# Second attention of a two-layer cross-attention kernel: keys and values of a batch projected in one product of 512 columns

## The chip, the cores and the metric

The program runs on one core of a Trainium2 chip. Its time is the device time of one execution in microseconds (us). Before the change the median of three runs is 2076.61 us (2076.38 to 2080.72). The engines are named as in the profile: PE (TensorE), with PEld for its weight loads, DVE (VectorE), ACT (ScalarE), POOL (GpSimd) and SP, which issues most DMAs.

## The reference, cut to what matters

The network takes 16 batches of 56 text tokens through two layers. Each layer is a cross-attention to 1500 context tokens of 128 features, followed by a feed-forward network (a mixture of 32 experts in the second). The change is in the second layer's attention alone. It has 16 heads of 16 features. Per batch it computes

```python
k, v = ctx @ Wk + bk, ctx @ Wv + bv          # the last 16 context tokens: Wkv_dca, bkv_dca
k = layer_norm_per_head(k)                   # over the 16 features of a head
p_main, p_extra = softmax(q @ k_main.T / 4), softmax(q @ k_extra.T / 4)
o = p_main @ v_main + p_extra @ v_extra
```

in float32. The 16 extra tokens have weights, norms and a softmax of their own; the kernel keeps them as the first 16 of its 1500 context rows.

## The kernel before, in words

`attend_heads` (L1035) runs the second attention. The 16 heads of a batch are split into two **groups** of 8 heads (128 features), so there are 32 groups. The 1500 keys are twelve **tiles** of 125; three **chunks** of 500 keys serve as units for norms and scores.

A preparation block (L1071 to L1118) loads the weights, takes the mean over each head out of the key weights and biases on DVE, and splits the biases into bf16 parts. The main block then runs all engines side by side, each with its own list of instructions in a fixed order, joined by semaphores. The list is written as **rounds** t = 0 to 35 of twelve **steps** j = 0 to 11. In round t an engine works on group t (key transposes, scores), on group t-1 (last score chunk, exponentials), on group t-2 (transposes of the probabilities, weighted sums), and projects keys and values for groups t+1 and t+2.

- **Projection** (`project`, L1281): PE multiplies one tile of the raw context (F32) by 256 columns of one group's weights [keys, values], then adds the key bias with a bf16 product of 128 columns. Two tiles make a pair that fills the one PSUM bank `kv_ps`; ACT copies it to SBUF (`keep`, L1404), and only then may PE write the bank again. A step with such a pair is a **slot**; each round has six (`PROJECT`, L1051). Tile 0 holds the extra tokens, whose 16 rows are overwritten by a further product (L1292).
- **Norms**: POOL squares a chunk of keys (L1195), DVE sums the squares per head (L1480), and after the third chunk DVE begins an inverse root (L1484) that POOL finishes in eleven small steps (`norms`, L1200). POOL multiplies the three chunks (`normalise`, L1216). This runs once for each group, at step 8 of the round before the group's own.
- **Key turn** (`turn_keys`, L1303): PE transposes the normalised keys of a chunk at steps 1, 5 and 9; ACT applies scale and bias. Key turns and transposed probabilities (`turn`, L1328) share two PSUM banks in turn: the key turn of step 5 takes the bank that DVE's copy of step 4 (L1528) has emptied.
- **Scores** (`scores`, L1315) run at steps 4, 8 and 0 of the next round; DVE negates and copies them (L1499); ACT takes the exponentials (L1435) at steps 4 to 10 of the next round; `weigh` (L1351) sums values.

Round 0 is preceded by the projection of group 0 and of half of group 1. Every four rounds are one pass of a hardware loop (`bodies`, L1157), with the first four and the last eight rounds written out.

Of the kernel before, what the change touches and what calls it, by code (L numbers as in the profile page):

```python
# [10 lines left out]
ALU = mybir.AluOpType  # L11
# [1023 lines left out]
def attend_heads(nc, ctxT_in, wkv, bk, affine_in, pair_mask_in, pair_sel_in, ident_in, qT):  # L1035
# [8 lines left out]
    GROUPS = 4  # L1044
    PAIRS = NKT // 2
# [3 lines left out]
    PAIR = (2, 3, 4, 5, 0, 1)  # L1049
    TILE = (4, 5, 6, 7, 8, 9, 10, 11, 1, 2, 3, 0)  # L1050
    PROJECT = {2: (1, 3), 3: (1, 4), 5: (1, 5), 6: (2, 0), 9: (2, 1), 11: (2, 2)}  # L1051
    AHEAD = 3
    with ExitStack() as ctx:
        sc = Scope(nc, ctx, "a1")
        ident = sc.sb("ident", [128, 128])
        w = sc.sb("w", [DC, 2, 2, 2 * WG])
        bias_rows = sc.sb("bias_rows", [96, 2, 2, WG], BF16)
# [3 lines left out]
        pair_sel = sc.sb("pair_sel", [TT, 2 * HD1])  # L1061
        consts = sc.sb("consts", [128, 4])
        rawT = [sc.sb(f"rawT{p}", [DC, SK]) for p in range(2)]
        ctx_loaded, kv_made = [sc.sem(f"ctx_ld{p}") for p in range(2)], sc.sem("kv_made")

        def load(sp, b, p):

            wait(sp, kv_made, 2 * PAIRS * (b - 1))
            sp.dma_start(rawT[p][:, :], ctxT_in[bass.ds(b, 1)].rearrange("b c k -> c (b k)")).then_inc(ctx_loaded[p], 16)

        with ExitStack() as prep:  # L1071
            pc = Scope(nc, prep, "w1")
            bias = pc.sb("bias", [96, 2, 2, WG])
            part = pc.sb("part", [96, 2, 2, WG], BF16)
            mean = pc.sb("mean", [128, 4, GH])
            bmean = pc.sb("bmean", [96, 4, GH])
# [5 lines left out]
            def _(sp):  # L1082
                load(sp, 0, 0)
                sp.dma_start(w[:, :, :, :], wkv).then_inc(loaded, 16)
# [17 lines left out]

            @block.vector
            def _(dve):
# [4 lines left out]
                for m, x, n in ((mean, w, 128), (bmean, bias, 96)):  # L1109
                    keys = x[:, :, :, 0:WG].rearrange("p a b (h e) -> p (a b) h e", e=HD1)  # L1110
# [3 lines left out]
                                              .broadcast_to([n, 4, GH, HD1]), ALU.subtract))  # L1114
                for row in (0, 32, 64):
                    ch.link(dve.tensor_copy(part[:, :, :, :], bias[:, :, :, :]))
                    ch.done(dve.tensor_copy(bias_rows[row:row + 1], part[row:row + 1]))
                    ch.link(dve.tensor_tensor(bias[:, :, :, :], bias[:, :, :, :], part[:, :, :, :], ALU.subtract))  # L1118

        kv = [sc.sb(f"kv{p}", [KT, NKT, 2 * WG]) for p in range(GROUPS)]  # L1120
        k_sq = [sc.sb(f"k_sq{p}", [KT, 4, WG]) for p in range(2)]
        k_full = [sc.sb(f"k_full{p}", [WG, SK]) for p in range(2)]
        var, k_r, t1, t2 = (sc.sb(n, [KT, NKT * GH]) for n in ("var", "k_r", "n1", "n2"))
# [31 lines left out]
        NORM_STEPS = 10  # L1155

        def bodies(eng, start, body):  # L1157

            start()
            body(0, lambda k: k >= 0)  # L1160
            with eng.Fori(1, B // 2 - 1) as i:
                body(i, lambda k: True)
            body(B // 2 - 1, lambda k: k < GROUPS)
            body(B // 2, lambda k: k < 0)
# [915 lines left out]
```

## Time and profile before

| | |
|---|---|
| median of three runs | 2076.61 us |
| the profiled execution | 2069.96 us, its span 2068.2 us |
| second attention in it | 926.7 us (first load) to 1734 us |
| projection begins | 941.5 us |
| first key turn of group 0, 2, 31 | 969.5, 1010.7, 1689.0 us |
| busy over the span | PE 1816, DVE 1378, ACT 1024, POOL 886 us |

All times of rows are from the start of the span. The granted clock (PEclk) is given as a share of full speed: 1.00 is 2.4 GHz, 0.50 is 1.2 GHz. A PE matmul's duration includes the time through the array, so what a product costs in a dense stretch is the distance to the next one's start. The profile shows an F32 product as two instructions.

### The profile page before, as it was taken

What the parts mean: (1) busy time and instruction counts of PE and PEld (TensorE: products, weight loads), DVE (VectorE), ACT (ScalarE), POOL (GpSimd) and SP (SyncE); (2) the same over time, 40 slices, a digit from 0 to 9 for tenths busy, and PEclk for the clock granted to TensorE, in tenths of its full rate; (3) what the DMA queues carried; (4) which work ended last, traced back from release to release, by engine and by line L of the source; (5) the groups of instructions that cost most, each with busy time, mean ns of one, the idle gap of its engine ahead of it and who ended that gap; (6) DMA issues with size and microseconds to landing.
All of it is one profiled execution on the core that took longest, in us unless ns stands there. A gap on an engine that the chain in (4) does not pass through costs nothing. (4 is left out here: it accounts for less than half of the span.)

```text
span 2068.2 us, 39641 instructions
## 1 busy us (share of the span) xinstructions
PE 1816.0 (88%) x13612; PEld 1502.0 (73%) x13612; DVE 1378.1 (67%) x3579; ACT 1023.8 (50%) x1677; POOL 885.8 (43%) x930
## 2 busy tenths in 40 slices
PE   6699999999999967946799999999999986499998
PEld 6578888888888857844566666666666664399997
DVE  2287898888888736452566666665666665588887
ACT  3345555555555532301566666666666662144343
POOL 2165564565465000002554455544455440166664
PEclk9899999999999988975999999999999998699999
DMA  4423323222322161011000000000000001133331
GB/s 148 148 60 96 86 60 91 81 69 67 104 69 60 27 227 61 1 46 38 16 17 17 17 16 16 17 16 21 27 17 16 1 2 51 41 112 114 101 115 60
DMA packets 77200, 121.47 MB, mean 59 GB/s; under 512 B 9684, under 2 KB 57204, under 8 KB 76568
## 3 DMA queue, kind: packets, MB, share of 16 engines
q1 hardware_dynamic: 72472, 112.39, 18.0%
q10 hardware_dynamic: 4608, 7.34, 1.0%
q8 instruction: 92, 1.51, 0.3%
q14 instruction: 28, 0.23, 0.0%
HBM read 103.02 MB, written 16.69 MB: 58 GB/s over the span
## 5 line engine op out<-in xcount | busy, mean ns | idle before, releaser
L517 ACT CAST a_pT_hi<-a_t 125x512 fp32r<-125x512 f32 x336 | 175.3, 595 | 279.8 <-PE a_t L466 279.8
L1288 PE MATMUL a_kv_ps<-a_w,a_rawT 128*125 128x256 f32 x768 | 243.7, 422 | 40.6 <-ACT a_kv L1408 24.8
L1499 DVE TENSOR_SCALAR_CACHE_REDUCE a_probs<-a_s 112x500 f32<-112x500 f32 (+1 forms) x384 | 247.4, 664 | 41.0 <-PE a_s L1324 41.0
L1347 PEld LDWEIGHTS a_t<-a_ident,a_probs 112*125 112x125 f32 x1536 | 198.0, 189 | 102.3 <-issue 79.5
L1347 PE MATMUL a_t<-a_ident,a_probs 112*125 112x112 f32 x1536 | 255.4, 290 | 16.1 <-issue 9.3
L565 DVE CUSTOM_DVE_ANT_0 a_probs<-a_s,cx_mask_add 128x500 f32<-128x500 f32 x336 | 218.0, 677 | 48.0 <-issue 47.9
L1528 DVE COPY a_pT<-a_t 125x448 f32<-125x448 f32 x192 | 119.6, 623 | 162.7 <-PE a_t L1347 162.5
L578 DVE TENSOR_TENSOR a_pT_lo<-a_t,a_pT_hi 125x512 fp32r<-125x512 f32 x336 | 210.8, 682 | 11.1 <-ACT a_pT_hi L517 11.1
L1435 ACT ACTIVATE a_probs<-a_probs,a_row_min 112x1484 f32<-112x1484 f32 x128 | 196.3, 1533 | 3.3 <-DVE a_row_min L1522 3.2
L1408 ACT COPY a_kv<-a_kv_ps 125x512 f32<-125x512 f32 x192 | 112.5, 586 | 157.2 <-PE a_kv_ps L1289 155.8
L539 ACT ACTIVATE a_probs<-a_probs,a_row_min 128x1500 f32<-128x1500 f32 x112 | 175.5, 1567 | 27.8 <-DVE a_row_min L570 27.8
L1195 POOL TENSOR_TENSOR a_k_sq<-a_kv 125x512 f32<-125x512 f32 x96 | 100.0, 1041 | 199.9 <-ACT a_kv L1408 199.8
L1288 PEld LDWEIGHTS a_kv_ps<-a_w,a_rawT 128*125 128x125 f32 x768 | 118.9, 196 | 80.4 <-ACT a_kv L1408 34.8
L466 PEld LDWEIGHTS a_t<-a_ident,a_probs 128*125 128x125 f32 x1344 | 163.4, 187 | 12.1 <-ACT a_probs L539 3.9
L147 PE MATMUL a_o_ps<-a_pT_hi,cx_c_hi 125*128 125x512 f32 (+1 forms) x384 | 150.8, 393 | 22.5 <-DVE a_pT_lo L578 22.5
L466 PE MATMUL a_t<-a_ident,a_probs 128*125 128x128 f32 x1344 | 165.3, 273 | 1.9 <-ACT a_probs L539 1.9
L1428 ACT COPY a_pT<-a_t 125x448 f32<-125x448 f32 x192 | 102.1, 532 | 113.6 <-PE a_t L1347 113.6
L42 POOL TENSOR_TENSOR cx_cT_hi<-cx_rawT,cx_ones 128x1500 fp32r<-128x1500 f32 x16 | 43.0, 2689 | 268.8 <-DMA cx_raw<-in_ctx 254.0
L147 PE MATMUL a_s<-cx_cT_hi,cx_q_hi 128*128 128x500 f32 x336 | 131.9, 393 | 16.2 <-POOL cx_q_lo L203 15.8
L148 PE MATMUL a_o_ps<-a_pT_lo,cx_c_hi 125*128 125x512 f32 (+1 forms) x384 | 141.1, 367 | 0.0
L149 PE MATMUL a_o_ps<-a_pT_hi,cx_c_lo 125*128 125x512 f32 (+1 forms) x384 | 141.1, 367 | 0.0
L1859 POOL TENSOR_TENSOR ex_up_p<-ex_up_c,ex_share 128x448 f32<-128x448 f32 x66 | 95.7, 1451 | 94.2 <-DVE ex_up_c L1949 93.4
(321 smaller groups left out, 4407.9 us busy)
## 6 DMA issues: line engine op xcount, KB each, us to landing
ex_share<-p_d SPq DMA_DIRECT2D x33, 448.0 KB, 3.9
ew_raw<-in_expert_w SPq DMA_DIRECT2D x33, 384.0 KB, 4.3
cx_rawT<-in_ctxT SPq DMA_DIRECT2D x16, 750.0 KB
cx_raw<-in_ctx SPq DMA_DIRECT2D x16, 750.0 KB
a_rawT<-in_ctxT SPq DMA_DIRECT2D x16, 750.0 KB, 4.2
q_d<-pq_q SPq DMA_DIRECT2D x4, 1792.0 KB, 6.3
cx_q_raw<-q_d SPq DMA_DIRECT2D x16, 448.0 KB, 14.2
c_raw<-o_d SPq DMA_DIRECT2D x4, 1792.0 KB, 8.3
```

What stands on the lines that cost most here:

```text
L147: pe.matmul(out, w_hi, m_hi, start=first, stop=False)
L148: pe.matmul(out, w_hi, m_lo, start=False, stop=False)
L149: return pe.matmul(out, w_lo, m_hi, start=False, stop=last)
L466: mm = pe.transpose(t_ps[f][0:KT, k * RT:(k + 1) * RT], probs[s % 2][:, j * KT:(j + 1) * KT], ident[:, :])
L517: act.copy(pT_hi[unit][:, 4 * f:4 * f + 4, r * RT:(r + 1) * RT], t_ps[f][0:KT, :].rearrange("p (k t) -> p k t", t=RT)).then_inc(turn_hi, 1)
L539: act.activation(probs[s % 2][:, :], probs[s % 2][:, :], ACT.Exp, scale=-1.0, bias=row_min[:, s % 2:s % 2 + 1], accum_out=sums[:, unit, r: ...
L565: ins = dve.tensor_tensor_reduce(probs[s % 2][:, keys], s_ps[c][:, 0:CK], cx.mask_add[p][:, keys], -SCALE, BIG, ALU.add, ALU.min, part_min ...
L578: dve.tensor_tensor(pT_lo[unit][:, 4 * f:4 * f + 4, rows], t_ps[f][0:KT, :].rearrange("p (k t) -> p k t", t=RT), pT_hi[unit][:, 4 * f:4 * ...
L1288: pe.matmul(out, rawT[p][:, j * KT:(j + 1) * KT], w[:, 0, g, :], start=True, stop=False)
L1347: mm = pe.transpose(bank[0:KT, r * TT:(r + 1) * TT], probs[q % 2][:, r, TILE[j] * KT:(TILE[j] + 1) * KT], ident[0:TT, 0:TT])
L1435: act.activation(probs[p][:, r, DCA:SK], probs[p][:, r, DCA:SK], ACT.Exp, scale=-1.0, bias=row_min[:, p, r:r + 1], accum_out=sums[:, p, r: ...
L1499: dve.tensor_scalar(probs[p][:, r, first + lo:first + CK], s_ps[0:TT, r, lo:CK], -SCALE, BIG, ALU.mult, ALU.min, accum_out=part_min[:, p, ...
```

## The change

Both groups of a batch are projected together. The context and the weights [values | keys], 512 columns, are split into an upper and a lower part in float32r; one product becomes three passes of 512 columns (upper by upper, upper by lower, lower by upper) into the same bank. POOL makes the two parts of the context (`split`), DVE those of the weights in the preparation block. A slot now holds one tile for both groups, where it held two tiles of one group. Sums of squares, norm chain and normalisation run once for a batch on twice the width, and the hardware loop is written out.

```diff
-    PROJECT = {2: (1, 3), 3: (1, 4), 5: (1, 5), 6: (2, 0), 9: (2, 1), 11: (2, 2)}
-    AHEAD = 3
+    EVEN, ODD = {2: 5, 3: 6, 5: 7, 6: 8, 9: 9, 11: 10}, {2: 11, 5: 0, 6: 1, 7: 2, 9: 3, 11: 4}
+    AHEAD = 5
...
+        def load(sp, b):
+            wait(sp, split_done, NCH * b)
+            sp.dma_start(rawT[:, :], ctxT_in[b]).then_inc(ctx_loaded, 16)
+
+        def split(pool, b, c):
+
+            cols = slice(CHUNK[c] * CK, (CHUNK[c] + 1) * CK)
+            pool.wait_ge(ctx_loaded, 16 * (b + 1))
+            wait(pool, kv_made, NKT * (b - 1) + 4 * (c + 1))
+            upper_part(pool, cT_hi[:, cols], rawT[:, cols], ones).then_inc(hi_split, 1)
+            if c == NCH - 1:
+                upper_part(pool, dcaT[:, :], rawT[:, 0:DCA], ones).then_inc(hi_split, 1)
+            pool.wait_ge(hi_split, (NCH + 1) * b + c + 1 + (c == NCH - 1))
+            pool.tensor_tensor(cT_lo[:, cols], rawT[:, cols], cT_hi[:, cols].bitcast(F32), ALU.subtract
+                               ).then_inc(split_done, 1)
...
+                ch.link(dve.tensor_copy(w_hi[:, :], w[:, 0]))
+                ch.done(dve.tensor_tensor(w_lo[:, :], w[:, 0], w_hi[:, :].bitcast(F32), ALU.subtract))
...
-        def bodies(eng, start, body):
...
-            with eng.Fori(1, B // 2 - 1) as i:
-                body(i, lambda k: True)
...
+            queries(0)
+            for c in range(NCH):
+                square(0, c)
+            norms(0)
+            for c in range(NCH):
+                normalise(0, c)
+            for c in range(2):
+                split(pool, 1, c)
+            for t in ITERATIONS:
+                if there(t - 2):
+                    space_inverse(t - 2)
+                    extra(t - 2)
+                if there(t + 1):
+                    queries(t + 1)
+                b = t // 2 + 1 if t % 2 == 0 else (t + 1) // 2
+                if t % 2 == 0 and b < B:
+                    split(pool, b, 2)
+                    square(b, 0)
+                if t % 2 == 1 and b + 1 < B:
+                    split(pool, b + 1, 1)
+                if there(t - 1):
+                    extra_less(t - 1)
+                if t % 2 == 0 and b < B:
+                    square(b, 1)
+                if t % 2 == 0 and b + 1 < B:
+                    split(pool, b + 1, 0)
+                if t % 2 == 1 and b < B:
+                    square(b, 2)
+                    norms(b)
+                    for c in range(NCH):
+                        normalise(b, c)
...
+            def project(b, pos):
+                j = TILE[pos]
+                cols = slice(j * KT, (j + 1) * KT)
+                if pos % 4 == 0:
+                    pe.wait_ge(split_done, NCH * b + pos // 4 + 1)
+                wait(pe, kv_kept, NKT * b + pos)
+                out = kv_ps[0:KT, :]
+                pe.matmul(out, cT_hi[:, cols], w_hi[:, :], start=True, stop=False)
+                pe.matmul(out[:, HS:2 * HS], one_rows[:, 0:KT], bias_rows[:, 0, :], start=False, stop=False)
+                pe.matmul(out, cT_hi[:, cols], w_lo[:, :], start=False, stop=False)
+                mm = pe.matmul(out, cT_lo[:, cols], w_hi[:, :], start=False, stop=True)
...
+            for pos in range(NKT):
+                project(0, pos)
+            for pos in range(AHEAD):
+                project(1, pos)
...
-                        if j in (1, 5, 8) and there(q + 1):
-                            sum_squares(t + 1, (q + 1) % GROUPS, (1, 5, 8).index(j))
-                        if j == 8 and there(q + 1):
-                            begin_norms(t + 1)
+                    if t % 2 == 0 and j in (3, 8) and b < B:
+                        sum_squares(b, (3, 8).index(j))
+                    if t % 2 == 1 and j == 5 and b < B:
+                        sum_squares(b, 2)
+                        begin_norms(b)
```

Three places show how the lists of instructions change. On PE, a slot in a round before (L1288 the projection, L1289 its bias, L1347 a transpose of probabilities):

```order
L1347 MATMUL a_t<-a_ident,a_probs 125x112 x4
L1288 MATMUL a_kv_ps<-a_w,a_rawT 125x256
L1289 MATMUL a_kv_ps<-a_bias_rows,a_one_rows 125x128
L1288 MATMUL a_kv_ps<-a_w,a_rawT 125x256
L1289 MATMUL a_kv_ps<-a_bias_rows,a_one_rows 125x128
L1347 MATMUL a_t<-a_ident,a_probs 125x112 x4
```

and the same slot after (`a_w_hi`, `a_cT_hi` are upper parts, `a_w_lo`, `a_cT_lo` lower ones; L1388 is the transpose):

```order
L1388 MATMUL a_t<-a_ident,a_probs 125x112 x4
L1326 MATMUL a_kv_ps<-a_w_hi,a_cT_hi 125x512
L1327 MATMUL a_kv_ps<-a_bias_rows,a_one_rows 125x256
L1328 MATMUL a_kv_ps<-a_w_lo,a_cT_hi 125x512
L1329 MATMUL a_kv_ps<-a_w_hi,a_cT_lo 125x512
L1388 MATMUL a_t<-a_ident,a_probs 125x112 x4
```

Four products of two widths have become three passes with one wider bias between them.

On POOL, behind the norm chain of group 0 at the start, before (L1221 normalises, L1195 squares, L1185 prepares queries):

```order
L1214 TENSOR_TENSOR a_k_r<-a_n,a_k_r 125x96 [waits a1_norm_steps]
L1221 TENSOR_TENSOR a_kv<-a_kv,a_k_r 125x4x128 [waits a1_k_rooted]
L1221 TENSOR_TENSOR a_kv<-a_kv,a_k_r 125x4x128 x2
L1195 TENSOR_TENSOR a_k_sq<-a_kv 125x512 [waits a1_k_summed,a1_kv_kept]
L1185 TENSOR_TENSOR a_q_pair<-qT,a_pair_mask 128x112
```

and after, behind the norm chain of batch 0 (L1256 normalises, L42 and L1096 are the two halves of a split):

```order
L1249 TENSOR_TENSOR a_k_r<-a_n,a_k_r 125x192 [waits a1_norm_steps]
L1256 TENSOR_TENSOR a_vk<-a_vk,a_k_r 125x1024 [waits a1_k_rooted]
L1256 TENSOR_TENSOR a_vk<-a_vk,a_k_r 125x1024 x2
L42 TENSOR_TENSOR a_cT_hi<-a_rawT,a_ones 128x500 [waits a1_kv_made,a1_ctx_ld]
L1096 TENSOR_TENSOR a_cT_lo<-a_rawT,a_cT_hi 128x500 [waits a1_hi_split]
```

The first split of batch 1 stands behind the whole norm chain and all three normalisations of batch 0; a second split follows it.

On DVE, steps 1 to 4 of a round before (L1480 sums squares, L1528 empties a transpose bank, L1499 takes scores, L1522 the row minimum):

```order
L1480 TENSOR_REDUCE a_var<-a_k_sq 125x32 [waits a1_k_rooted,a1_squared]
L1528 COPY a_pT<-a_t 125x448 [waits a1_weighed,a1_turned]
L1499 TENSOR_SCALAR a_probs,a_part_min<-a_s 112x484
L1539 TENSOR_TENSOR a_o_own<-a_o_ps,a_inv_all 128x112 [waits a1_inv_kept,a1_weighed]
L1541 TENSOR_REDUCE qT<-a_o_own 128x56 [waits a1_o_taken]
L1499 TENSOR_SCALAR a_probs,a_part_min<-a_s 112x484
L1522 TENSOR_REDUCE a_row_min<-a_part_min 112x4 [waits a1_score_kept]
L1528 COPY a_pT<-a_t 125x448 [waits a1_weighed,a1_turned]
```

and in an even round after (L1513 sums squares, L1561 empties a bank, L1533 takes scores):

```order
L1561 COPY a_pT<-a_t 125x448 [waits a1_weighed,a1_turned]
L1533 TENSOR_SCALAR a_probs,a_part_min<-a_s 112x484
L1572 TENSOR_TENSOR a_o_own<-a_o_ps,a_inv_all 128x112 [waits a1_o_done,a1_inv_kept,a1_weighed]
L1574 TENSOR_REDUCE qT<-a_o_own 128x56 [waits a1_o_taken]
L1533 TENSOR_SCALAR a_probs,a_part_min<-a_s 112x484
L1556 TENSOR_REDUCE a_row_min<-a_part_min 112x4 [waits a1_score_kept]
L1513 TENSOR_REDUCE a_var<-a_k_sq 125x64 [waits a1_k_rooted,a1_squared]
L1561 COPY a_pT<-a_t 125x448 [waits a1_weighed,a1_turned]
```

The first sum of squares has moved from step 1 to step 3 of even rounds, directly ahead of the copy that empties the bank of step 4. Odd rounds have only the third sum, at step 5.

## Rows read from the trace of the kernel before

**Rows 1.** Stages: us; busy us (instructions) of PE, PEld, DVE, ACT, POOL; clock, DMA.

```profile
941.00:970.00 29.00, 23.00 (x60) 14.27 (x61) 2.48 (x5) 4.98 (x9) 9.25 (x17) 0.50 0.08 27
...
1011.00:1689.00 678.00, 630.23 (x6533) 455.25 (x6531) 418.05 (x1245) 439.99 (x750) 334.02 (x639) 0.99 0.05 16
```

**Rows 2.** Waits, 1000 to 1700 us: who waited for whom, us, times, longest.

```profile
PE a_t L1311 <- POOL a_kv L1221: 25.2, 25, 1.6
...
PE a_kv_ps L1288 <- ACT a_kv L1408: 16.5, 59, 2.0
```

**Rows 3.** PE, order of time: start, us; key turns and a loop edge.

```profile
1010.71 0.65 PE L1311 MATMUL a_t<-a_ident,a_kv 125*128 125x125 f32 x4 [1.25 <-POOL a_kv L1221]
...
1147.50 0.68 PE L1347 MATMUL a_t<-a_ident,a_probs 112*125 112x112 f32 x4 [1.97 <-issue]
...
1689.03 1.09 PE L1311 MATMUL a_t<-a_ident,a_kv 125*128 125x125 f32 x4 [1.58 <-POOL a_kv L1221]
```

**Rows 4.** PE, order of time: one slot; the further product of tile 0.

```profile
1307.04 0.60 PE L1288 MATMUL a_kv_ps<-a_w,a_rawT 128*125 128x256 f32 x2
1307.48 0.22 PE L1289 MATMUL a_kv_ps<-a_bias_rows,a_one_rows 96*125 96x128 bf16 x1
1307.54 0.65 PE L1288 MATMUL a_kv_ps<-a_w,a_rawT 128*125 128x256 f32 x2
...
1308.08 0.64 PE L1347 MATMUL a_t<-a_ident,a_probs 112*125 112x112 f32 x4
...
1318.89 0.61 PE L1292 MATMUL a_kv_ps<-a_w,a_rawT 128*16 128x256 f32 x2
...
1319.48 0.70 PE L1288 MATMUL a_kv_ps<-a_w,a_rawT 128*125 128x256 f32 x2
```

**Rows 5.** PE, order of time, first attention: float32r passes of 512 columns behind transposes.

```profile
401.47 0.47 PE L147 MATMUL a_o_ps<-a_pT_hi,cx_c_hi 125*128 125x512 f32 x1
401.79 0.39 PE L148 MATMUL a_o_ps<-a_pT_lo,cx_c_hi 125*128 125x512 f32 x1
402.01 0.39 PE L149 MATMUL a_o_ps<-a_pT_hi,cx_c_lo 125*128 125x512 f32 x1
```

**Rows 6.** POOL: durations of L1195 (min/median/max ns); costliest groups (busy, mean ns).

```profile
L1195 POOL TENSOR_TENSOR a_k_sq<-a_kv x96: 1037/1041/1043, 947.6 to 1678.4; 125x512 f32<-125x512 f32 x96
...
L1221 POOL TENSOR_TENSOR a_kv<-a_kv,a_k_r 125x512 f32<-125x512 f32 x63 | 65.0, 1060 | 1.6
...
L195 POOL TENSOR_TENSOR cx_cT_lo<-cx_rawT,cx_cT_hi 128x1500 fp32r<-128x1500 f32 x10 | 34.3, 3428 | 0.8
...
L42 POOL TENSOR_TENSOR cx_cT_hi<-cx_rawT,cx_ones 128x1500 fp32r<-128x1500 f32 x10 | 26.9, 2690 | 169.0 <-DMA cx_raw<-in_ctx 154.2 <-DVE a_part_min L565 14.8
```

**Rows 7.** POOL, order of time: from the first of four small steps to the next.

```profile
1317.01 0.40 POOL L1226 TENSOR_TENSOR a_inv_cols<-a_pair_sel,a_inv 112x128 f32<-112x128 f32 x1
...
1318.23 1.04 POOL L1195 TENSOR_TENSOR a_k_sq<-a_kv 125x512 f32<-125x512 f32 x1
```

**Rows 8.** DVE, costliest groups, 1000 to 1500 us.

```profile
L1499 DVE TENSOR_SCALAR_CACHE_REDUCE a_probs<-a_s 112x500 f32<-112x500 f32 x172 | 112.1, 670 | 23.8 <-PE a_s L1324 23.8
L1528 DVE COPY a_pT<-a_t 125x448 f32<-125x448 f32 x126 | 78.5, 623 | 107.2 <-PE a_t L1347 107.1
...
L1480 DVE TENSOR_REDUCE a_var<-a_k_sq 125x32 f32<-125x512 f32 x64 | 43.7, 682 | 49.8 <-POOL a_k_sq L1195 49.8
```

**Rows 9.** Start of the stage, order of time: PE, then POOL.

```profile
941.51 1.19 PE L1288 MATMUL a_kv_ps<-a_w,a_rawT 128*125 128x256 f32 x2 [15.87 <-PEq L1071]
...
944.54 1.22 PE L1288 MATMUL a_kv_ps<-a_w,a_rawT 128*125 128x256 f32 x2 [0.67 <-ACT a_kv L1408]
...
969.47 1.04 PE L1311 MATMUL a_t<-a_ident,a_kv 125*128 125x125 f32 x4
...
963.46 0.35 POOL L1204 TENSOR_TENSOR a_n<-a_var,a_consts 125x96 f32<-125x96 f32 x1 [1.29 <-DVE a_k_r L1490]
...
968.22 3.09 POOL L1221 TENSOR_TENSOR a_kv<-a_kv,a_k_r 125x512 f32<-125x512 f32 x3
```

More of the change, by code:

```diff
@@ L1155, in attend_heads, with there @@
         NORM_STEPS = 10
-        def bodies(eng, start, body):
-            start()
-            body(0, lambda k: k >= 0)
-            with eng.Fori(1, B // 2 - 1) as i:
-                body(i, lambda k: True)
-            body(B // 2 - 1, lambda k: k < GROUPS)
-            body(B // 2, lambda k: k < 0)
-        def ring(q, j, is_key):
-            pos = 15 * q + j + sum(s < j for s in TURN_SLOTS) + is_key
-            return pos % 2
+        ITERATIONS = range(NG + 4)
+        def there(u):
+            return 0 <= u < NG
@@ L1171, in _, with values, keys, half @@
+        def values(u):
+            return u // 2 % NV
+        def keys(u):
+            return NV + u // 2 % NK
+        def half(u):
+            return slice(u % 2 * WG, u % 2 * WG + WG)
+        def ring(t, j, is_key):
+            pos = 15 * t + j + sum(s < j for s in TURN_SLOTS) + is_key
+            return t_ps[pos % 2]
         @block.sync
         def _(sp):
-            load(sp, 1, 1)
-            for p in range(2):
-                load(sp, 2 + p, p)
-            with sp.Fori(2, B // 2) as i:
-                for p in range(2):
-                    load(sp, 2 * i + p, p)
+            for b in range(1, B):
+                load(sp, b)
@@ L1277, in _ @@
-            bodies(pool, start, body)
+            queries(0)
[27 more added lines that the diff above has]
+                    norms(b)
+                    for c in range(NCH):
+                        normalise(b, c)
@@ L1338, in turn @@
                         kept(u - 1, NKT - 2 + j)
-                elif j % 4 == 3 and with_keys:
+                elif j % 4 == 3 and there(u + 2):
                     pe.wait_ge(k_scaled, SCALED * (u + 2) + j // 4 + 1 + (j == NKT - 1))
@@ L1400, in _ @@
-            bodies(pe, start, body)
+            for pos in range(NKT):
+                project(0, pos)
+            for pos in range(AHEAD):
+                project(1, pos)
+            for t in ITERATIONS:
+                for j in range(NKT):
+                    if there(t - 2):
+                        turn(t - 2, j)
+                    if j in TURN_SLOTS and there(t):
+                        turn_keys(t, j // 4)
+                    if j == 0 and there(t - 1):
+                        scores(t - 1, 2)
+                    if j == 4 and there(t):
+                        scores(t, 0)
+                    if j == 8 and there(t):
+                        scores(t, 1)
+                    b, pos = projected_in(t, j)
+                    if b < B:
+                        project(b, pos)
+                    if j == 1 and there(t - 3):
+                        weigh(t - 3, NW - 1)
+                        spread(t - 3)
+                    if j in (4, 7, 10) and there(t - 2):
+                        weigh(t - 2, j // 3 - 1)
@@ L1409, in keep, with scale_keys @@
                          ).then_inc(kv_kept, 1)
-            def scale_keys(u, q, c):
-                bank = t_ps[ring(q, TURN_SLOTS[c], 1)]
+            def scale_keys(u, c):
+                bank = ring(u, TURN_SLOTS[c], 1)
                 act.wait_ge(k_turned, NCH * u + c + 1)
-                if not (isinstance(u, int) and u < 2):
+                if there(u - 2):
                     act.wait_ge(scored, NCH * (u - 2) + c + 1)
```

410 lines of the change are left out of this document (180 added, 230 removed).

## Prediction

> **What bounds the kernel now.** I read the table of stages first [rows 1], then the waits of the stage that is changed [rows 2], then PE in order of time for a few rounds [rows 3, 4]. From 1011 to 1689 us, the full rounds, PE is busy 630 of 678 us at a granted clock of 0.99, and no other engine reaches two thirds of the stretch. So PE's own list sets the pace there. What it waits for is small and always the same: POOL's first normalised chunk ahead of the key turn of step 1 (25.2 us in 25 waits) and ACT's copy of the one projection bank (16.5 us) [rows 2]. In front of the rounds it is otherwise: from 941 to 970 us the clock is 0.50, and PE and ACT hand that one bank back and forth [rows 1, 9].
>
> From the first key turn of group 2 to that of group 31 PE needs 1689.0 - 1010.7 = 678.3 us, 23.39 us for each of 29 rounds [rows 3]. The waits of rows 2 are 41.7 us over some 30 rounds, 1.4 us each. An edge of the hardware loop costs PE 1.97 us [rows 3], once in four rounds, 0.5 us a round. PE's own work is therefore about 23.4 - 1.4 - 0.5 = 21.5 us a round.
>
> **The slot.** Before, a slot lasts 1308.08 - 1307.04 = 1.04 us: 0.44 for the first product, 0.06 for a bias, 0.48 and 0.06 for the second pair [rows 4]. A float32r pass of 512 columns costs 0.32 us directly behind transposes and 0.22 to 0.23 in a row [rows 5]. The new slot is one pass behind transposes (0.32), a bias of twice the columns (0.12), a pass behind a bias (0.23 and the 0.04 by which the second product of rows 4 exceeds the first) and a last pass (0.23): 0.94 us. No row shows float32r with bf16 in between. The lower bound is three passes at 0.23 and 0.12, 0.81 us; the upper one has 0.32 for each pass, 1.08 us. I take 0.94, since each piece in it has the neighbour that its row has. Six slots a round save 0.6 us. Tile 0's further product costs 0.59 us for each group now [rows 4], and twice that for both at 512 columns: nothing. The loop edges go, 0.5 us. PE's own work falls to 21.5 - 0.6 - 0.5 = 20.4 us; the tighter hand-over of the bank (an odd round has slots at steps 5, 6 and 7, with an exponential of ACT in between) gives back about 0.5: 20.9 us.
>
> **The ring through POOL.** The wait for the first normalised chunk goes. In odd rounds DVE now begins the norm at step 5, three steps earlier, and odd groups find their keys already normalised. What is late next is POOL. Its list from the norm chain on holds twice the width, and the splits are new on it. I scale its durations by two lines through rows 6: with one full operand 0.19 us + 1.67 ns a column (1041 at 512, 2690 at 1500), with two 0.19 us + 2.16 ns (3428 at 1500). From DVE's third sum, at step 5 of an odd round, the chain is: the sum of 1024 columns 1.3 us (0.68 at 512 [rows 8]; between 1.05 and 1.36, by whether its fixed part doubles), the beginning of the root 0.6 (POOL's wait of 1.29 less the sum of 0.68 [rows 8, 9]), the eleven small steps 6.8 (968.22 - 963.46 = 4.76 at 96 columns [rows 9], and 11 times 0.16 to 0.21 for 96 more), three normalisations 5.8 (3 x 1.93), the four small steps for other groups 1.2 [rows 7], the split of the third chunk with its 16 extra columns 2.5 (1.02, 0.21, 1.27), the square of the next batch's first chunk 1.9. Then DVE, which stands at its first sum at step 3 of the even round and can do nothing else: sum 1.3, and only behind it the copy that empties the bank of step 4, 0.62 [rows 8]. For that bank PE's key turn of step 5 waits. With some 0.1 us for each of four hand-overs: 22.4 us.
>
> From that key turn PE has eleven of twelve steps to the scores at step 4 of the next odd round, 11/12 x 20.9 = 19.2 us, and DVE two score copies and their start, 1.5 us [rows 8], until its third sum. The ring closes in 22.4 + 19.2 + 1.5 = 43.1 us for two rounds, 21.6 for one. PE alone would be at 20.9, so the ring is what ends last, by 0.7 us a round. I take 21.7, with 0.1 for the small waits along it. The gain is 23.4 - 21.7 = 1.7 us, over 29 rounds 49 us. Round 30 has no slots any more, where it had three: 3 us.
>
> POOL's part of the splits that is not on this ring (two of three chunks) lies in its idle time: it is busy 334 of 678 us [rows 1], 11.5 us a round, and gets 7.4 us more for each batch, 3.7 a round. The loads wait for the third split of a batch and have the rest of an even round to land. DVE's third sum at step 5 stands ahead of the scores of that step only. ACT's copies are as many and as wide as before.
>
> **The start.** Here the change costs. A slot at half clock takes 944.54 - 941.51 = 3.03 us [rows 9]. Its two F32 products stream four passes of 256 columns each (0.44 us at full clock [rows 4]) and two biases: 2304 columns, 1.92 us at 1.2 GHz, and 1.1 us of hand-over. The new slot streams 1792, so 2.6 us. Before, six slots and a norm chain lay ahead of the first key turn; now there are twelve and tile 0's product, 33 us in all. Then comes the longer chain: square 1.9, sum 1.3, 0.6, 6.8, and all three normalisations, 5.8, because POOL's list has the first split of batch 1 behind them, 2.3 more. PE stands in front of batch 1's first tile all that time, 18.7 us, and then has five slots, 12.3 us, ahead of the first key turn. With 1.2 us for the two DVE steps on the weights in the preparation block (an estimate from the 0.68 of DVE's sum over 512 columns [rows 8]) that is 65 us, where 969.47 - 941.51 = 28.0 stand now: +37 us. Rounds 0 and 1 get shorter, since round 0 has no norm chain to wait for: some 14 us (six slots with their hand-overs, two scores) and 16 us (scores by 4 us, then 1.3, 0.6, 6.8, 1.9 and the waits between), against 1010.7 - 969.5 = 41.2: -11 us. POOL comes out of its start late once, +2 us. Net +28 us. If the clock returned during this, the seventeen slots would take about 1.6 us (0.94 and a hand-over of 0.67 [rows 9]) instead of 2.6, and the start would cost 11; if nothing of rounds 0 and 1 came back, 39.
>
> **The sum.** -49 - 3 + 28 = -24 us. The profiled execution took 2069.96 us (span 2068.2), which would become 2046; the median of the runs shown lies 6.6 us higher, and so does the forecast for the median: 2076.6 - 24 = 2052.5 us. A difference under 0.2%, 4 us, is no change for this kernel.
>
> **Rivals.**
> - *PE alone (0.25).* POOL and DVE have slack that my chain doesn't see, and PE runs at 20.9 us a round: 0.8 x 29 = 23 us more, 2029; with the clock back early at the start, 2015. For it: PE is by far the busiest engine [rows 1]. Against: PE already waits for POOL in nearly every round [rows 2], and POOL's work has grown.
> - *The slot costs as much as before (0.10).* Each pass pays what the first one in rows 5 pays, 1.08 us. Then PE's part of the ring grows by 11/12 x 6 x 0.14 = 0.8 us a round, 22 us: 2075. For it: bf16 and transposes stand between the passes. Against: the second product of rows 4 pays only 0.04 behind a bias.
> - *POOL's list takes over (0.13), slower.* Its chain from the third sum to the bank of step 4 is one line of some twenty dependent instructions. If it is 15% longer than scaled, the ring grows by 3.4 us, 1.7 a round, and all of the gain in the rounds is gone: 2052.5 + 49 = 2101. It decides from 1.65 us on (24/29 x 2), 7% of the chain; 1.4 us would be reached if the three normalisations ran at the slope of two full operands. For it: every other engine waits behind it. Against: its 96 squares lie within 1037 and 1043 ns whatever runs beside them [rows 6].
>
> The Trainium skill, GPSIMD Engine Reference, section "Key points", says that GpSimd shares its SBUF interfaces with VectorE and contends with VectorE instructions that use a two-port mode or take two SBUF inputs. By that rule the longer chain would stretch, which is the last rival; the trace doesn't show it for the present neighbours, as the 1037 to 1043 ns stand beside a DVE that is busy 418 of 678 us, mostly on PSUM.
>
> **How the numbers follow.** The forecast has 0.52, with 2040 to 2066 for itself (the bounds of the sum and the slot on the ring, a start between 11 and 39). The range of 8 in 10 takes in most of the first rival and the near part of the last: 2020 to 2083. Faster by over 0.2%: the forecast, the first rival and 0.02 of the second, 0.79. Within 0.2%: 0.09, from the second and the last rival's near end. Slower: 0.12.
>
> **What would show it.** In the profile after: a slot of 0.94 us from its first pass to the next transpose; no wait of PE for POOL at step 1; instead, in even rounds, DVE waiting for POOL's square and PE's key turn of step 5 waiting for DVE's copy by about a microsecond; rounds of 21.7 us; in the start, PE idle for some 19 us behind the first twelve tiles, and the first key turn near 1007 us. The prediction is wrong if that wait is missing (the first rival), if the slot is above 1.05, or if the first key turn comes before 990.

## The result and the profile after

The changed kernel takes 2042.15 us (median of 4 runs, 2040.87 to 2046.6) where the kernel before takes 2076.49: ratio 0.984, 95% interval 0.981 to 0.986, 34 us less. The forecast was 2052.5, 24 less. The two profiled executions differ by 23.4 us (spans 2068.2 and 2044.8): before was profiled in one of its shortest runs (mean granted clock 0.952), after in its longest (0.937; the other three had 0.940 to 0.942 and were 3 to 6 us shorter). The terms below go by the profiled pair.

The table of stages of the profile after, with the columns of [rows 1]; the first row answers to the start, the second to the full rounds:

```profile
943.00:1008.00 65.00, 32.65 (x70) 16.02 (x71) 6.19 (x9) 9.37 (x16) 25.91 (x27) 0.50 0.07 24
1042.00:1626.00 584.00, 543.91 (x5742) 383.94 (x5739) 381.51 (x1093) 404.84 (x702) 359.16 (x453) 0.98 0.06 19
```

The start has grown from 28 to 63 us, at half clock and with PE busy half of the time. In the rounds PE is as full as before (0.93 of the stretch), and POOL has gone from 0.49 to 0.61. Its waits there, 1042 to 1661 us, where [rows 2] had 25.2 us for POOL's normalised chunk (who waited for whom: us, times, longest):

```profile
POOL a_inv_cols L1261 <- PE a_o_ps L1407: 127.8, 27, 10.1
...
DVE a_var L1513 <- POOL a_k_sq L1230: 38.2, 14, 3.4
...
PE a_t L1351 <- issue: 23.8, 14, 1.9
...
PE a_kv_ps L1326 <- ACT a_vk L1446: 16.1, 48, 0.5
```

No key turn waits for POOL any more. One wait of 1.7 us in each even round has come in its place; "issue" names no releaser, and the order of time shows one. An even round of the profile after, all engines:

```profile
1303.59 0.40 POOL L1261 TENSOR_TENSOR a_inv_cols<-a_pair_sel,a_inv 112x128 f32<-112x128 f32 x1 [1.06 <-PE a_o_ps L1407]
...
1304.82 1.02 POOL L42 TENSOR_TENSOR a_cT_hi<-a_rawT,a_ones 128x500 fp32r<-128x500 f32 x1
...
1306.09 1.25 POOL L1096 TENSOR_TENSOR a_cT_lo<-a_rawT,a_cT_hi 128x500 fp32r<-128x500 f32 x1
...
1307.29 1.90 POOL L1230 TENSOR_TENSOR a_k_sq<-a_vk 125x1024 f32<-125x1024 f32 x1
...
1309.22 1.22 DVE L1513 TENSOR_REDUCE a_var<-a_k_sq 125x64 f32<-125x1024 f32 x1 [2.68 <-POOL a_k_sq L1230]
...
1310.36 0.61 DVE L1561 COPY a_pT<-a_t 125x448 f32<-125x448 f32 x1
...
1311.08 1.07 PE L1351 MATMUL a_t<-a_ident,a_vk 125*128 125x125 f32 x4 [1.68 <-issue]
...
1311.80 0.77 PE L1326 MATMUL a_kv_ps<-a_w_hi,a_cT_hi 128*125 128x512 f32 x1
...
1314.41 0.47 PE L1326 MATMUL a_kv_ps<-a_w_hi,a_cT_hi 128*125 128x512 f32 x1
```

POOL ends its square at 1309.19, DVE its sum at 1310.44 and its copy at 1310.97, PE starts at 1311.08: the stall that was forecast, at the step that was forecast. Two things in it were not. POOL stands idle for 1.06 us at the top, waiting for PE's small product of step 1. And behind the stall the granted clock is 0.50 from 1311 to 1314 us, so that the key turn takes 1.07 us (0.59 elsewhere) and a pass of the slot behind it 0.77 (0.47 again at 1314.41). 6 of 14 even rounds last 22.3 to 22.7 us in this way, the others 21.55 to 21.57.

A slot of the profile after on PE, where [rows 4] had 1.04 us:

```profile
1319.04 0.48 PE L1326 MATMUL a_kv_ps<-a_w_hi,a_cT_hi 128*125 128x512 f32 x1
1319.36 0.28 PE L1327 MATMUL a_kv_ps<-a_bias_rows,a_one_rows 96*125 96x256 bf16 x1
1319.39 0.48 PE L1328 MATMUL a_kv_ps<-a_w_lo,a_cT_hi 128*125 128x512 f32 x1
1319.71 0.39 PE L1329 MATMUL a_kv_ps<-a_w_hi,a_cT_lo 128*125 128x512 f32 x1
1319.94 0.59 PE L1388 MATMUL a_t<-a_ident,a_probs 112*125 112x112 f32 x4
```

From start to start: 0.32, 0.03, 0.32, 0.23, together 0.90 us. The bias of 256 columns costs 0.03 and the pass behind it the full 0.32. Last the start, PE and POOL, against [rows 9]:

```profile
945.67 0.76 PE L1326 MATMUL a_kv_ps<-a_w_hi,a_cT_hi 128*125 128x512 f32 x1 [19.23 <-PEq L1099]
...
975.40 1.89 PE L1332 MATMUL a_kv_ps<-a_w,a_dcaT 128*16 128x512 f32 x2
...
988.72 5.71 POOL L1256 TENSOR_TENSOR a_vk<-a_vk,a_k_r 125x1024 f32<-125x1024 f32 x3
994.39 1.02 POOL L42 TENSOR_TENSOR a_cT_hi<-a_rawT,a_ones 128x500 fp32r<-128x500 f32 x1
...
996.77 0.79 PE L1326 MATMUL a_kv_ps<-a_w_hi,a_cT_hi 128*125 128x512 f32 x1 [19.27 <-POOL a_cT_lo L1096]
...
1008.62 1.03 PE L1351 MATMUL a_t<-a_ident,a_vk 125*128 125x125 f32 x4
```

PE stands for 19.27 us, of which POOL spends 5.71 on normalisations that no one needs yet, with the split that PE waits for behind them.

### The profile page after: what moved, and what is told of

Read it like the earlier page. It is cut to its first block and busy times, and to the rows that moved or that the text cites. A ratio compares the mean times of both kernels' runs of the same rounds, so it can differ in the third digit from the quotient of the medians.

```text
span 2044.8 us, 37004 instructions
## 1 busy us (share of the span) xinstructions
PE 1773.6 (87%) x13180; PEld 1455.2 (71%) x13180; DVE 1369.8 (67%) x3501; ACT 1017.1 (50%) x1677; POOL 949.7 (46%) x771
## 5 line engine op out<-in xcount | busy, mean ns | idle before, releaser
L1388 PEld LDWEIGHTS a_t<-a_ident,a_probs 112*125 112x125 f32 x1536 | 210.3, 193 | 102.4 <-issue 75.5
L1533 DVE TENSOR_SCALAR_CACHE_REDUCE a_probs<-a_s 112x500 f32<-112x500 f32 (+1 forms) x384 | 246.2, 664 | 32.6 <-PE a_s L1365 32.6
L1388 PE MATMUL a_t<-a_ident,a_probs 112*125 112x112 f32 x1536 | 250.7, 289 | 7.7 <-ACT a_pT L1465 5.0
L1561 DVE COPY a_pT<-a_t 125x448 f32<-125x448 f32 x192 | 119.7, 623 | 159.8 <-PE a_t L1388 159.8
L1446 ACT COPY a_vk<-a_kv_ps 125x512 f32<-125x512 f32 x192 | 112.1, 584 | 149.8 <-PE a_kv_ps L1329 112.8
L42 POOL TENSOR_TENSOR cx_cT_hi<-cx_rawT,cx_ones 128x1500 fp32r<-128x1500 f32 x16 | 43.0, 2687 | 268.3 <-DMA cx_raw<-in_ctx 268.3
L1326 PE MATMUL a_kv_ps<-a_w_hi,a_cT_hi 128*125 128x512 f32 x192 | 100.3, 523 | 70.7 <-ACT a_vk L1446 32.2
L1230 POOL TENSOR_TENSOR a_k_sq<-a_vk 125x1024 f32<-125x1024 f32 x48 | 90.9, 1894 | 98.8 <-ACT a_vk L1446 98.7
L148 PE MATMUL a_s<-cx_cT_lo,cx_q_hi 128*128 128x500 f32 x336 | 131.2, 391 | 0.0
```

The lines of the kernel that those rows point to most:

```text
L148: pe.matmul(out, w_hi, m_lo, start=False, stop=False)
L1388: mm = pe.transpose(bank[0:KT, r * TT:(r + 1) * TT], probs[u % 2][:, r, TILE[j] * KT:(TILE[j] + 1) * KT], ident[0:TT, 0:TT])
L1533: dve.tensor_scalar(probs[p][:, r, first + lo:first + CK], s_ps[0:TT, r, lo:CK], -SCALE, BIG, ALU.mult, ALU.min, accum_out=part_min[:, p, ...
L1561: dve.tensor_copy(pT[:, j, :], ring(u + 2, j, 0)[0:KT, 0:ROWS]).then_inc(turn_dve, 1)
```

## The experiments

All start from the kernel after, but for one, which starts from the kernel before. In each the kernel before was timed beside it, at 2073.6 to 2078.6 us (medians); "full rounds" are the 27 from the first key turn of group 2 to that of group 29, 23.47 us each before and 21.59 after.

**The sum later.**

```
-                    if t % 2 == 0 and j in (3, 8) and b < B:
-                        sum_squares(b, (3, 8).index(j))
+                    if t % 2 == 0 and j in (6, 8) and b < B:
+                        sum_squares(b, (6, 8).index(j))
```

> Only the DVE sum over the squares of a batch's first chunk moves, from step 3 to step 6 of an even round, so that the copies that empty the bank of step 4 no longer stand behind it. Theory A (this one sum makes PE's 1.68 us stall at the key turn of step 5, and nothing else is late there): the 14 stalls go, 23.5 us, and with them the stretch at half clock behind some of them, up to 6 us; full rounds fall from 21.59 to 20.5-20.7 us and the time from 2042 to 2012-2019. Rival B (POOL's list is the pace; its split, square and norm chain come as late as before and PE only waits for them one step on, at a slot or a key turn): the wait returns as PE <- POOL, rounds stay above 21.2, time 2032-2042.

2012.7 us, ratio 0.970 (0.968 to 0.971): 29 less than after. The stall is gone, and so is half clock in the rounds. Its full rounds, then key turns of three groups (an odd round and an even one between them):

```profile
1042.00:1626.00 584.00, 562.97 (x6090) 396.37 (x6090) 405.73 (x1164) 425.24 (x740) 378.35 (x479) 1.00 0.06 19
```

```profile
1306.90 0.59 PE L1351 MATMUL a_t<-a_ident,a_vk 125*128 125x125 f32 x4
...
1328.03 0.59 PE L1351 MATMUL a_t<-a_ident,a_vk 125*128 125x125 f32 x4
...
1347.76 0.49 PE L1351 MATMUL a_t<-a_ident,a_vk 125*128 125x125 f32 x3
```

Odd rounds stay at 21.13, even ones fall from 21.57 to 19.73; the mean is 20.38. Theory A holds: one instruction in DVE's order cost 29 us.

**The square ahead of the split.**

```
+                    square(b, 0)
                     split(pool, b, 2)
-                    square(b, 0)
```

> Only POOL's order in even rounds changes: the square over the next batch's first chunk stands ahead of the split of its third chunk. Theory A (the chain inside one even round, from PE's product of step 1 over POOL's four small steps, split, square, DVE's sum and copy to the key turn of step 5, is 1.68 us too long; without the 2.47 us of the split it ends 0.8 us early): the stall goes as it did with the late sum, time 2010-2018. Rival B (the split is needed as early: the slot of step 6 then waits for POOL): a wait PE <- POOL or <- issue of 0.5 to 1.5 us appears at step 6, time 2025-2040.

2013.91 us, ratio 0.970 (0.967 to 0.973), full rounds 20.36, no wait at step 6: theory A. The stall goes when either end of the chain gives, so the chain itself, not a property of the sum, is its cause.

**A longer norm chain.**

```
-        NORM_STEPS = 10
+        NORM_STEPS = 12
...
+                ch.link(pool.tensor_tensor(t, y, y, ALU.mult))
+                ch.link(pool.tensor_tensor(t, y, y, ALU.mult))
                 ch.link(pool.tensor_tensor(t, t, v, ALU.mult))
```

> One step of the norm chain is done three times (the same value written again), so that POOL's chain is 1.15 us longer for each batch. Theory A (the prediction's ring: third sum, norm chain, normalisations, small steps, split, square, sum, copy, and PE's way back): each two rounds grow by 1.15 us, the stall of the key turn of step 5 from 1.68 to 2.8, time 2042 + 16 = 2058. Theory B (POOL has 1.06 us left between the last normalisation and PE's product that it waits for in step 1, so the ring closes inside one even round, from that product to the key turn of step 5): the slack takes it up, POOL's wait falls from 1.06 to 0, the stall grows by 0.1, time 2042-2045.

2046.84 us, ratio 0.988 (0.986 to 0.989). By the time this lies between the theories, some 5 to 8 us above after. The profile places it. Its waits, then a round in order of time:

```profile
POOL a_inv_cols L1263 <- PE a_o_ps L1409: 102.6, 13, 8.7
...
PE a_t L1353 <- issue: 24.4, 14, 1.9
```

```profile
1257.38 5.72 POOL L1258 TENSOR_TENSOR a_vk<-a_vk,a_k_r 125x1024 f32<-125x1024 f32 x3
...
1263.06 0.40 POOL L1263 TENSOR_TENSOR a_inv_cols<-a_pair_sel,a_inv 112x128 f32<-112x128 f32 x1
...
1270.54 0.62 PE L1353 MATMUL a_t<-a_ident,a_vk 125*128 125x125 f32 x4 [1.75 <-issue]
```

POOL's wait in even rounds is used up (13 waits instead of 26 from 1045 to 1620 us), the stall grew by 0.05 us, and full rounds take 21.53. In the rounds theory B holds. The rest is outside them: the first key turn of group 2 comes 3.1 us later than after (1045.83 against 1042.71), since in the start the norm chain does lie on the path, and behind group 29 another 1.2 us are lost, where one key turn waits 0.98 us for POOL.

**The splits ahead in the start.**

```
-            for c in range(NCH):
-                square(0, c)
+            square(0, 0)
+            split(pool, 1, 0)
+            square(0, 1)
+            split(pool, 1, 1)
+            square(0, 2)
             norms(0)
             for c in range(NCH):
                 normalise(0, c)
-            for c in range(2):
-                split(pool, 1, c)
```

> Only POOL's list at the start changes: the two splits of batch 1 stand between the squares of batch 0 instead of behind the norm chain and the three normalisations. Theory A (PE's 19.3 us of idle time in front of batch 1's first tile is only the place of the split in POOL's list; the five tiles then run beside the norm chain): first key turn near 990 instead of 1008.6, time 2042 - 18 = 2024. Rival B (the norm chain is what is late anyway, and the splits ahead of it push it back): the key turn stays at 1003-1009, time 2037-2042. Rival C (with no pause PE also gets the full clock earlier): first key turn near 982 and rounds 0 and 1 shorter, time 2010-2018.

2027.46 us, ratio 0.978 (0.976 to 0.979), 15 less: theory A. Its first tile of batch 1 and its first key turn on PE, in order of time:

```profile
977.31 0.46 PE L1327 MATMUL a_kv_ps<-a_w_hi,a_cT_hi 128*125 128x512 f32 x1 [0.77 <-ACT a_vk L1447]
...
989.78 1.10 PE L1352 MATMUL a_t<-a_ident,a_vk 125*128 125x125 f32 x4 [4.39 <-POOL a_vk L1256]
```

The first key turn is at 989.78, and group 2's at 1026.71, 16.0 earlier than after. Part of rival C shows too: the clock is full from 977 on, so the five tiles take 8 us. But PE then waits 4.39 us for the norm chain, and is at half clock again behind that.

**Two banks for the first seventeen tiles.**

```
+        def first_bank(b, pos):
+            n = NKT * b + pos
+            return s_ps[:, 0, :] if n < NKT + AHEAD and n % 2 else kv_ps
...
-                wait(pe, kv_kept, NKT * b + pos)
-                out = kv_ps[0:KT, :]
+                wait(pe, kv_kept, NKT * b + pos - (NKT * b + pos < NKT + AHEAD))
+                out = bank[0:KT, :]
```

> Only the first seventeen tiles go by turns into two banks; the splits of batch 1 stay behind the normalisations, the sum stays at step 3. Theory A (the twelve tiles are done at 960 instead of 977; POOL's chain behind them, square to split, lasts 19 us whatever lies ahead of it, and PE's wait with it): first key turn near 988, time 2042 - 20 = 2022. Rival B (the start is POOL's chain alone, and the earlier tiles only lengthen PE's wait): first key turn above 1002, time above 2036. Rival C (PE has the full clock behind its pause too, five tiles in 5 us): first key turn near 983, time 2014-2018.

2015.16 us, ratio 0.970 (0.968 to 0.973). The key turn is where theory A has it, and group 2's is 22.1 us earlier than after; the full clock does not outlast PE's pause. The stretch in that pause, then the key turn:

```profile
973.00:983.00 10.00, 1.72 (x5) 1.32 (x6) 0.00 (x0) 0.00 (x0) 9.77 (x8) 0.50 0.00 0
```

```profile
988.10 0.59 PE L1356 MATMUL a_t<-a_ident,a_vk 125*128 125x125 f32 x4
```

The time is 7 us lower than A says. Part of that is that only 2 of its even rounds last over 22 us in the profile: full rounds take 21.42, 4.6 us less over 27. With the 22.1 that is 26.7 us, where the medians differ by 27.0. The profiled executions differ by 30.2; the other 3.5 lie behind group 31's first key turn.

**The sum and the splits together.**

> The late sum and the earlier splits, with one bank in the start. Theory A (the costs of the rounds and of the start are apart, so their gains add): 2042 - 29 - 15 = 1998, first key turn 989-990, 20.4 us a round; what remains to the kernel with two banks, 18 us, is then the price of the one bank. Rival (part of one gain is in the other, by the clock or by POOL being late once): above 2004.

1996.65 us, ratio 0.961 (0.959 to 0.964), first key turn 989.37, full rounds 20.38: the two gains add.

**All three.**

> The late sum and the earlier splits together, and the first seventeen tiles go by turns into two banks (the projection's and one of the scores', which is free until then), so that PE has the next tile while ACT empties one. Theory A (the three costs are apart, and the start is limited by the hand-over of the one bank): no stall in the rounds, 20.4 us a round; a slot at half clock falls from 2.53 to 1.9 us, 2012.7 - 15 - 7 = 1990; if the denser work also brings the full clock in the start, 1.0 us a slot and 1975-1982. Rival B (the norm chain and normalisations of batch 0 are what is late in the start as soon as PE is not; with the tiles done earlier only the squares come earlier, and the clock falls again in PE's longer wait): first key turn 983-987, time 1993-1999. Rival C (the two gains overlap): above 2003.

1979.99 us, ratio 0.953 (0.950 to 0.956) to the kernel before and 0.969 (0.9527/0.9836) to the kernel after. It beats both. Of its start, the stages as above, and then PE's first key turn:

```profile
953.00:963.00 10.00, 10.00 (x45) 5.71 (x43) 2.91 (x3) 5.84 (x10) 9.35 (x7) 1.00 0.01 2
963.00:973.00 10.00, 1.22 (x5) 0.54 (x4) 1.27 (x3) 1.20 (x3) 7.79 (x12) 0.75 0.00 0
```

```profile
973.14 1.10 PE L1357 MATMUL a_t<-a_ident,a_vk 125*128 125x125 f32 x4 [8.92 <-POOL a_vk L1260]
```

With the next tile always ready PE is busy throughout and gets the full clock at 951: theory A in its second form (0.9 us a slot). What is left there is POOL's chain, 8.92 us of waiting behind seventeen finished tiles.

**The kernel before, loop written out.**

```
-            with eng.Fori(1, B // 2 - 1) as i:
+            for i in range(1, B // 2 - 1):
                 body(i, lambda k: True)
...
-            with sp.Fori(2, B // 2) as i:
+            for i in range(2, B // 2):
```

> The kernel before with one part of the change alone: its hardware loop over four groups a pass is written out. Theory A (an edge costs PE its 1.97 us five or six times, and straight code costs nothing of its own): 2076.5 - 10 = 2066. Rival B (straight code pays as much for the fetch of its instructions): 2074-2079. Rival C (the loop also kept addresses in registers, so that more than the edges goes): below 2060.

2060.91 us, ratio 0.994 (0.992 to 0.995): 13 to 14 less, between A and C. Full rounds take 22.88 instead of 23.47, 16 us over 27. Its waits on the normalised chunk, 1050 to 1630 us:

```profile
PE a_t L1311 <- POOL a_kv L1221: 18.4, 25, 0.7
```

So the edges go (five of 1.9 us in these rounds), and PE's waits for POOL, 1.0 us each inside the loop before, fall to 0.74 each. In total they hardly change: over the 1000 to 1700 us of [rows 2] they are 23.5 us in 30 waits here, 25.2 in 25 before, where five rounds with an edge show no such wait. The Trainium skill, "Runtime: NRT & Kernel Launch", section "Instruction fetch mechanics", says that a taken branch to a target outside the pages at hand stalls until its page is fetched, and that kernels prefer to unroll where they can. The trace agrees as far as it goes: 1.97 us at the edge of [rows 3], and no such gap in straight code. That the gap is a fetch is not shown.

**The slot as one F32 product.**

```
-                pe.matmul(out, cT_hi[:, cols], w_hi[:, :], start=True, stop=False)
-                pe.matmul(out[:, HS:2 * HS], one_rows[:, 0:KT], bias_rows[:, 0, :], start=False, stop=False)
-                pe.matmul(out, cT_hi[:, cols], w_lo[:, :], start=False, stop=False)
-                mm = pe.matmul(out, cT_lo[:, cols], w_hi[:, :], start=False, stop=True)
+                pe.matmul(out, cT_hi[:, cols].bitcast(F32), w_hi[:, :].bitcast(F32), start=True, stop=False)
+                mm = pe.matmul(out[:, HS:2 * HS], one_rows[:, 0:KT], bias_rows[:, 0, :], start=False, stop=True)
```

> The slot's three float32r passes and its bias become one F32 product of 512 columns over the upper parts and the same bias; the two products with the lower parts are left out of the computation, POOL's splits stay. Theory A (an F32 product pays twice the 0.44 us of 256 columns, and the bias 0.06): slot 0.95 instead of 0.88; of twelve slots in two rounds two lie in front of the stall and are hidden by it, 0.7 us more for two rounds, time 2042 + 9 = 2051. Rival B (what the change saves in a slot is only the number of products, not the passes): slot 0.88 or less, time 2038-2043. Rival C (a slot costs 1.04 us as before): time 2042 + 21 = 2063.

2064.28 us, ratio 0.995 (0.993 to 0.997). The time is that of rival C, the slot that of theory A (PE, in order of time: a key turn ahead of a slot, then a whole slot):

```profile
1154.83 0.59 PE L1349 MATMUL a_t<-a_ident,a_vk 125*128 125x125 f32 x4
1155.26 1.02 PE L1326 MATMUL a_kv_ps<-a_w_hi,a_cT_hi 128*125 128x512 f32 x2
...
1331.79 1.02 PE L1326 MATMUL a_kv_ps<-a_w_hi,a_cT_hi 128*125 128x512 f32 x2
1332.65 0.27 PE L1327 MATMUL a_kv_ps<-a_bias_rows,a_one_rows 96*125 96x256 bf16 x1
1332.77 0.59 PE L1386 MATMUL a_t<-a_ident,a_probs 112*125 112x112 f32 x4
```

0.98 us against 0.90. My expectation left out the start: there the first key turn comes at 1016.55, 7.9 us later, of which 6.7 are left at group 2's, and the full rounds take 22.12, 0.52 more (14 us over 27). Together that is 21 of the 22 us between the medians; the profiled executions differ by only 14.8, because this one is 6.2 us shorter behind group 31's first key turn. My expectation also left out what stands ahead of a slot: a key turn there keeps PE for 0.43 us again (1154.83 to 1155.26), where it is 0.35 in the profile after (1318.69 to 1319.04). So the three passes are worth 0.08 us within a slot and about as much ahead of it, 22 us in all; the other 0.06 below the 1.04 of before come from joining two products and two biases.

**Preparation with POOL apart.**

```
             pool.wait_ge(cleared, 8)
-            for c in range(NCH):
-                split(pool, 0, c)
...
+            for c in range(NCH):
+                split(pool, 0, c)
             queries(0)
```

> POOL's three splits of batch 0 move from the preparation block to the front of its list behind that block, so that DVE's steps on the weights and biases run with POOL idle. Theory A (POOL's two-operand subtractions and DVE's two-operand ones hold each other up): DVE's subtractions over 512 columns, 1.45 and 1.60 us beside POOL, take the 0.69 us that they took in the kernel before, POOL's lower part 1.24 instead of 1.40 and 1.78, and DVE's list ends 2.0 to 2.5 us earlier; the first tile then waits 2.3 us for POOL, so that the time stays within 2038-2046. Rival B (the longer durations come from the float32r output or from the cold start of the block): they stay at 1.4 to 1.6 us and the first tile comes 2.3 us later, 2043-2048.

2044.61 us, ratio 0.985 (0.982 to 0.988): theory A. The profile after, in order of time, POOL's splits beside DVE:

```profile
935.46 0.69 DVE L1144 TENSOR_TENSOR a_w<-a_w,w_mean 128x512 f32<-128x512 f32 x1
935.46 1.78 POOL L1096 TENSOR_TENSOR a_cT_lo<-a_rawT,a_cT_hi 128x500 fp32r<-128x500 f32 x1
...
937.21 1.01 POOL L42 TENSOR_TENSOR a_cT_hi<-a_rawT,a_ones 128x500 fp32r<-128x500 f32 x1
937.31 1.45 DVE L1144 TENSOR_TENSOR w_bias<-w_bias,w_bmean 96x512 f32<-96x512 f32 x1
...
938.92 1.40 POOL L1096 TENSOR_TENSOR a_cT_lo<-a_rawT,a_cT_hi 128x500 fp32r<-128x500 f32 x1
939.26 1.60 DVE L1147 TENSOR_TENSOR a_w_lo<-a_w,a_w_hi 128x512 fp32r<-128x512 f32 x1
```

and the same instructions of this kernel, apart:

```profile
936.61 0.69 DVE L1142 TENSOR_TENSOR w_bias<-w_bias,w_bmean 96x512 f32<-96x512 f32 x1
...
937.79 0.69 DVE L1145 TENSOR_TENSOR a_w_lo<-a_w,a_w_hi 128x512 fp32r<-128x512 f32 x1
...
944.37 1.24 POOL L1096 TENSOR_TENSOR a_cT_lo<-a_rawT,a_cT_hi 128x500 fp32r<-128x500 f32 x1
```

Which of the two is held up differs: at 935.46 it is POOL, at 937.31 and 939.26 DVE. DVE's list ends 2.4 us earlier, and the first tile starts at 945.66 all the same, behind POOL's first split now.

## Why the prediction came out

The direction and the place of the new stall held; the time lay 10 us below the forecast and well inside the range. In the profiled pair the sum is nearly the forecast's, and that is luck twice over: errors in its terms cancel, and this pair happens to differ by 23.4 us where the medians differ by 34. By its own terms, in that pair:

| Term | forecast | measured |
|---|---|---|
| slot | 0.94 | 0.90 |
| PE alone, a round | 20.9 | 20.38 (the sum later) |
| stall in an even round | about 1 | 1.70 (23.8/14) |
| a full round | 21.7 | 21.59 |
| 29 rounds, the two short ones too | -52 | -60.1 |
| start, to group 2's first key turn | +28 | +32.0 |
| behind group 31's first key turn | 0 | +4.7 |
| sum | -24 | -23.4 |

- *The rounds.* 678.3 us have become 618.24: 27 full rounds save 1.88 each, 50.8, the two at the end 9.3 where 6.4 were in the forecast (1.7 twice, and 3). What was mis-sized is PE's own work. Without its stall (the sum later) a round is 20.38 us, 0.67 of it waits for ACT's copy of the bank (0.5 forecast), which leaves 19.7 where the forecast has 20.4. And that 20.4 has the loop edges taken off twice, since its 21.5 is already without them: the reasons given lead to 20.9, and by the same ring to 21.9 a round. The own work of the kernel before is 21.67 us a round (loop written out, full rounds, each instruction counted to the next one's start, waits left out). It fell by 1.98, where 0.6 was forecast: 1.19 in the six slots with tile 0's product, 0.59 in the transposes of probabilities, 0.20 in the key turns (see the last section).
- *The ring.* This step named the wrong route. It ran from the third sum over the norm chain to the bank of step 4, 22.4 us. The pieces are nearly right (1.22 for a sum, 6.75 for the eleven steps, 5.72, 2.47 and 1.90 for normalisations, split and square), but POOL waits 1.06 us for PE's product of step 1 in the middle, and the longer norm chain showed that everything ahead of that wait has slack. The ring closes within one even round, and its length is set by four small steps, a split, a square, a sum and a copy. That 21.7 came out is luck: PE's own work was taken 1.2 us a round too long (20.9 for 19.7), the edges counted twice took 0.5 off again, and the hand-over of the bank was 0.2 and what the ring adds 0.4 too short (0.8 forecast, 21.59 - 20.38 = 1.2 measured).
- *PE alone*, the first rival, would have come, at 20.38 us a round, if the chain had been shorter; the sum three steps later and the square ahead of the split both show it. (With the clock back early its time is 2012 by its own terms, 2029 - 17, not 2015.) *The list 15% longer* did not come: in the rounds POOL's durations are those that were scaled. *The dear slot* did not come either, though the pass behind the bias does pay what the first one pays (0.32).
- *The start.* The idle time was 19.27 (18.7 forecast), twelve tiles and tile 0's product 31.8 (33), five slots 11.85 (12.3), the first key turn at 1008.62 (1007). What failed is the preparation: 1.2 us for two DVE steps, where the first tile came 4.2 us later, 0.8 of it from ahead of the stage. The steps cost 1.1 (0.43 and 0.69 with POOL apart), and the contention with POOL's splits 2.3 more. Rounds 0 and 1 gave back 7.1 us, not 11: they run partly at half clock (0.75 from 1033 to 1043 us).
- *The rule on shared interfaces.* The prediction gave it a rival and found no row for it. The row is in the preparation block: two-operand subtractions of DVE take 1.45 and 1.60 us beside POOL's splits and 0.69 apart, POOL's lower part 1.78 and 1.40 instead of 1.24. The Trainium skill, "SBUF — State Buffer", section "Who interferes with whom", says that a DVE instruction with two SBUF inputs contends with a GpSimd instruction that reads SBUF, and that the shared pair of ports is an exclusive lock. The trace agrees: the subtraction that starts at 939.26 ends 0.54 us behind POOL's end at 940.32, and the one of 937.31 ends 0.54 us behind POOL's end at 938.22, most of the 0.69 that either takes alone. Two small steps of DVE with one operand, at 934.87 and 936.90, take 0.56 and 0.38 us there and 0.18 apart; why these are held up too is not shown. In the rounds DVE reads PSUM or one operand, and there POOL's lower part takes 1.24 to 1.25 us.
- *Behind the rounds.* The 4.7 us have no cause in the change that a run shows. 1.6 of them lie between group 31's first key turn and the next stage's first product (PE waited 1.76 us at 1684, and the clock is 0.57 from 1685 to 1695). 3.1 lie from there to the end, in code that no kernel here changes: across the profiles of the twelve kernels it takes 327.5 to 331.2 us, 327.5 in that of before and 330.7 in that of after.

## What to carry to other kernels

When work is joined and done once for two groups, look in every engine's list at what stands behind its waits: here a sum three steps early on an engine with time to spare cost 29 us, and two splits behind work that no one needed yet cost 15. A wait that an engine has in the middle of a supposed ring cuts the ring; look for it before adding up the pieces. And a stage that hands one buffer back and forth can pay twice, for the hand-over and for the clock that PE is not granted: here 2.53 us a tile at 0.50 with one bank, 0.9 at 1.00 with two.

## What had not been expected of the hardware

- A stall of PE of 1.7 us is followed by half clock for some 3 us in 6 of 14 even rounds of after, in 4 with the splits ahead, in 2 with two banks, with the same instructions each time; such a round lasts 1.1 us longer.
- A bias of 256 bf16 columns between two float32r passes takes 0.03 us from start to start, where one of 128 took 0.06 between F32 products [rows 4]; but the pass behind it takes 0.09 more than the last one (0.32 against 0.23), so that the two come to 0.12.
- What stands beside a slot got cheaper without being changed. Before, in order of time on PE, a key turn ahead of a slot and the instruction behind the transposes that follow it:

```profile
1306.61 0.59 PE L1311 MATMUL a_t<-a_ident,a_kv 125*128 125x125 f32 x4
...
1308.65 0.78 PE L1357 MATMUL a_o_ps<-a_pT,a_kv 125*32 125x112 f32 x24
```

The key turn kept PE for 0.43 us (to the 1307.04 of [rows 4]), the transposes for 0.57 (from its 1308.08). After it is 0.35 (1318.69 to 1319.04) and 0.52 (1319.94 to 1320.46). With the slot as one F32 product the key turn ahead of it is back at 0.43, and the transposes behind stay at 0.52: the first difference goes with the product that follows. What makes the second is not shown.
